# Two chunks' products in one PSUM bank, and counts of pairs in place of chunks

## The chip, the cores and the metric

One core of a Trainium2 chip. The metric is the device time of one execution in microseconds; the kernel before took 2523.21 us (median of 3 runs, 2520.03 to 2523.46).

## The reference, cut

A relational graph layer over 12,500 nodes of width 256 and 212,500 edges in 8 types, sorted by target, then an attention layer over 64 slices per head.

```python
# _L0_gnn_ref
hW = jnp.einsum('nd,rde->rne', h, weight)
msg = hW[edge_type, src]
m = jax.ops.segment_sum(msg, dst, num_segments=num_nodes)
deg = jnp.maximum(jax.ops.segment_sum(jnp.ones_like(dst, dtype=h.dtype), dst, num_segments=num_nodes), 1.0)[:, None]
return h @ sl_w.T + sl_b + m / deg
...
# _L0_ffn_ref: projections, softmax over slices, tokens, small attention, back to the rows
slice_weights = jax.nn.softmax((x_mid @ W_slice + b_slice) / temp, axis=-1)
slice_token = jnp.einsum('bhnc,bhng->bhgc', fx_mid, slice_weights)
...
out_x = jnp.einsum('bhgc,bhng->bhnc', out_slice, slice_weights)
return out_x @ W_out + b_out
...
# reference
x = x + _L0_gnn_ref(_layernorm(x, axis=-1), L0_gnn_weight, L0_gnn_sl_w, L0_gnn_sl_b, edge_index, edge_type_8, 12500)
x = x + _L0_ffn_ref(_layernorm(x, axis=-1)[None], ...)[0]
```

## The kernel before

The main pass goes through 98 tiles of 128 nodes and, beside them, 98 x 17 chunks of 128 edges. For each chunk GpSimd gathers 128 rows of 256 floats (one buffer for each of the 17 chunks of a tile), VectorE has built a 128x96 selector (type and local target; four batches of chunks per tile, the first after chunk 4), TensorE multiplies (two products of 96 columns, into one of three PSUM banks) and VectorE adds the 128x192 result to a ring of sums, `acc`, at an offset that it loads. Between the chunks each engine does its steps for tiles some periods back, in a fixed order: TensorE the "messages" (sums times type weights, a quarter each after chunks 1, 4, 7 and 11), transposes, logits and tokens; VectorE the degree, normalisation and softmax steps ahead of the addition of the same chunk number. VectorE writes the normalised tile (`s_xn`) in its step of chunk 5, and TensorE transposes it (L829) after its chunk 6. Seven tiles are a turn; the first two turns and the last are unrolled, the eleven between are a loop.

Of the kernel before, what the change touches and what calls it, by code (L numbers as in the profile page):

```python
# [6 lines left out]
ALU = mybir.AluOpType  # L7
# [8 lines left out]
P = 128  # L16
# [4 lines left out]
TILES = -(-N // P)  # L21
NP = TILES * P

CPT = -(-E // N)
LOC = 12
CHUNKS = TILES * CPT
# [13 lines left out]
BATCH = ((0, 5), (5, 9), (9, 13), (13, 17))  # L40
NB = len(BATCH)
BANKS = 3

BACK = 2
EARLY = 2
# [492 lines left out]
def main_pass(nc, scope, sb, ps, sem, passed, x, dst, typ, table, sums, mid, ident, ones, acc, idx,  # L538
# [153 lines left out]
    def tile_dve(dve, i, k, n, general=False):  # L692

        t = i if general else i * TPT + k
        turn = i
        if n == S_OWNADD:
            dve.wait_ge(own_ps, t + 1)
            nc.vector.tensor_tensor(bs[:, k, :], p_x[:, 0:D], bs[:, k, :], ALU.add).then_inc(own_ok, 1)
        if n == S_DEG:
            if general:  # L700
                dve.wait_ge(m_in, t * 16 + 16)
                nc.vector.tensor_scalar(deg[:, 0:1], m[:, D:MW], 1.0, None, ALU.max).then_inc(deg_ok, 1)
            else:
                dve.wait_ge(msg_ok, t + 1)
                nc.vector.tensor_scalar(deg[:, 0:1], p_acc[:, D:MW], 1.0, None, ALU.max).then_inc(deg_ok, 1)  # L705
            dve.wait_ge(deg_ok, t * 2 + 1)
            nc.vector.reciprocal(deg[:, 1:2], deg[:, 0:1]).then_inc(deg_ok, 1)
        if n == S_XS:

            behind(dve, sx_out[k], turn * 16)  # L710
            dve.wait_ge(own_ok, t + 1)
            dve.wait_ge(deg_ok, t * 2 + 2)
            nc.vector.scalar_tensor_tensor(out=sx[:, k, HG:ROW], in0=m[:, 0:D] if general else p_acc[:, 0:D], scalar=deg[:, 1:2],
                                           in1=bs[:, k, :], op0=ALU.mult, op1=ALU.add).then_inc(xs_ok, 1)
        if n == S_STATS:
            dve.wait_ge(xs_ok, t + 1)
            nc.vector.bn_stats(stats[:, :], sx[:, k, HG:ROW]).then_inc(stats_ok, 1)
        if n == S_AGGR:
            dve.wait_ge(stats_ok, t + 1)
            dve.sem_inc(passed, 1)  # L720
            nc.vector.bn_aggr(mv[:, :], stats[:, :]).then_inc(mv_ok, 1)
        if n == S_XN:

            behind(dve, tok_ps, t if general else t - TPT + 1)
            dve.wait_ge(rstd_ok, t + 1)
            nc.vector.tensor_scalar(xn[:, k, :], sx[:, k, HG:ROW], mv[:, 0:1], dev[:, 1:2], ALU.subtract, ALU.mult).then_inc(xn_ok, 1)


        if n == S_ADD:
            if ends(t, general) and t == TILES - 1:  # L730
                dve.wait_ge(summed, CHUNKS)
            else:
                behind(dve, ex_ok, t)
            dve.wait_ge(lg_ps, t + 1)
            nc.vector.tensor_tensor(softmax_in(t, general)[0], p_lg[:, :], bfull[:, :], ALU.add).then_inc(lg_ok, 1)
        if n == S_MIN:
            dve.wait_ge(lg_ok, t + 1)
            from_lg, to_least, _, _ = softmax_in(t, general)
            nc.vector.tensor_reduce(to_least, heads(from_lg), AX_X, ALU.min).then_inc(least_ok, 1)  # L739
        if n == S_INV:  # L740
            dve.wait_ge(ex_ok, t + 1)
            nc.vector.reciprocal(inv[:, 0, :], softmax_in(t, general)[3]).then_inc(inv_ok, 1)
        if n == S_REAL and not general and isinstance(t, int) and t == TILES - 1:

            dve.wait_ge(inv_ok, t + 1)
            nc.vector.tensor_scalar(inv[:, 0, :], inv[:, 0, :], real[:, 0:1], None, ALU.mult).then_inc(real_ok, 1)
        if n == S_SW:

            behind(dve, swT_ps, t)
            behind(dve, tok_ps, t)  # L750
            dve.wait_ge(inv_ok, t + 1)
            if not general and isinstance(t, int) and t == TILES - 1:
                dve.wait_ge(real_ok, 3)
            nc.vector.tensor_tensor(heads(sw[:, :]), heads(softmax_in(t, general)[2]), per_head(inv[:, 0, :]), ALU.mult).then_inc(sw_ok, 1)  # L754

        if n == S_SUM:
            dve.wait_ge(sum_ok, t + 1)
            dve.wait_ge(sw_ok, t + 1)
            nc.vector.tensor_tensor(sw_sum[:, :], sw_sum[:, :], sw[:, :], ALU.add).then_inc(sum_ok, 1)
# [306 lines left out]
    with nc.Block() as block:  # L1066
# [23 lines left out]
        @block.gpsimd  # L1090
        def _(pool):
            nc.gpsimd.iota(count[:, :], pattern=[[1, P]], base=0, channel_multiplier=0,  # L1092
                           allow_small_or_imprecise_dtypes=True).then_inc(consts, 1)
            nc.gpsimd.memset(eps[:, :], EPS).then_inc(consts, 1)
            nc.gpsimd.memset(real[:, :], 1.0).then_inc(real_ok, 1)
            pool.wait_ge(real_ok, 1)

            nc.gpsimd.affine_select(out=real[:, :], in_=real[:, :], compare_op=ALU.is_gt, fill=0.0, base=N - (TILES - 1) * P,
                                    pattern=[[0, 1]], channel_multiplier=-1).then_inc(real_ok, 1)
            general = pool.value_load(flag[0:1, 0:1], min_val=0, max_val=1)  # L1100
            with pool.If(general == 0):
                def turn(i, first, last):
                    for k in range(TPT):
                        p = i * TPT + k
                        if not (first and k < EARLY):
                            pool.wait_ge(idx_ok, p + 1 - EARLY)
                            pool.sem_inc(passed, 1)
                        for c in range(CPT):
                            if not (first and k == 0):

                                pool.wait_ge(summed, (p - 1) * CPT + c + 1)
                                pool.sem_inc(passed, 1)
                            pool.indirect_dma_start(  # L1113
                                out=rows[:, c, :], out_offset=None, in_=table,
                                in_offset=bass.IndirectOffsetOnAxis(ap=idx[:, k, c:c + 1], axis=0),
                            ).then_inc(gathered[c], 16)

                several(pool, TURNS, turn, 2)
            with pool.Else():
                general_pool(pool)  # L1120

        @block.scalar
        def _(act):
# [3 lines left out]
            with act.If(general == 0):  # L1127
                def lists(i, k):

                    p = i * TPT + k  # L1130
                    behind(act, summed, (p - 4) * CPT)
                    nc.scalar.activation(idx[:, k, :], srcs[:, bass.ds(p * CPT, CPT)], ACT.Copy).then_inc(idx_ok, 1)

                def clear(i, k):
# [43 lines left out]
        def _(dve):  # L1178
# [4 lines left out]
            with dve.If(general == 0):  # L1183
# [15 lines left out]
                    dve.wait_ge(folded, lap * 2 - 1)  # L1199
                    nc.vector.memset(spare, 0.0).then_inc(folded, 1)  # L1200

                def add(q, c, at, first):

                    if not first:

                        dve.wait_ge(added, q)
                    dve.wait_ge(summed, q + 1)
                    a = acc[:, :, bass.ds(at, LOC)]
                    nc.vector.tensor_tensor(a, a, p_chunk[:, c % BANKS, 0:KW].rearrange("p (a l) -> p a l", l=LOC), ALU.add).then_inc(added, 1)  # L1209

                for n in range(NB):
                    build(0, 0, n)
# [1 line left out]
                def turn(i, first, last):  # L1214
                    for k in range(TPT):
# [9 lines left out]
                        for c in range(CPT):  # L1225
                            q = p * CPT + c
                            _, at = nc.values_load_multi_w_load_instructions(
                                start_row[0:1, bass.ds(q, 1)], engines=(ENG.DVE,), min_val=0, max_val=RING - 1,
                                skip_runtime_bounds_check_because="the offsets lie inside the ring when the flag is clear")
                            for turn_, at_, off in work:  # L1230
                                tile_dve(dve, turn_, at_, off + c)
                            add(q, c, at[0], first and k == 0 and c == 0)
                            for n, (c0, c1) in enumerate(BATCH):
                                if ahead and c == c1 - 1:
                                    build(i + (k + 1) // TPT, (k + 1) % TPT, n)
# [34 lines left out]
        def _(pe):  # L1270
            pe.wait_ge(consts, 2)
            general = pe.value_load(flag[0:1, 0:1], min_val=0, max_val=1)
            with pe.If(general == 0):
                def chunk(i, k, c, first):
# [4 lines left out]
                            pe.wait_ge(built, p * NB + n + 1)  # L1279
                    pe.wait_ge(gathered[c], p * 16 + 16)  # L1280

                    back = BANKS if c >= BANKS else min(b for b in range(1, CPT) if (c - b) % CPT % BANKS == c % BANKS)
                    if not (first and k == 0 and c < BANKS):
                        pe.wait_ge(added, q - back + 1)
                    for h in range(DH):
                        e = nc.tensor.matmul(p_chunk[:, c % BANKS, h * KEYS:(h + 1) * KEYS], rows[:, c, h * P:(h + 1) * P],  # L1286
                                             spot[:, c, :], start=True, stop=True)
                    e.then_inc(summed, 1)

                def messages(i, k, n):  # L1290

# [295 lines left out]
```

## Time and profile before

| | before |
|---|---|
| time, median of 3 | 2523.21 us |
| profiled execution, its time / its span | 2520.91 us / 2519.2 us |
| TensorE busy | 2275.1 us (90%) |
| VectorE busy | 1335.9 us (53%) |
| ScalarE busy | 696.5 us (28%) |
| GpSimd busy | 1681.0 us (67%) |
| gathers L1113: busy / idle before | 1607.4 / 511.4 us |
| chunk products L1286: busy / idle before | 928.2 / 137.0 us |
| additions L1209: busy / idle before | 586.4 / 767.1 us |
| granted TensorE clock, mean | 0.986 of full |

Busy is the time in which an engine executes; idle before is what it stood still ahead of the instructions of that line. An engine that runs one instruction after another with a constant gap has idle time without waiting for anybody. In the timeline of an instruction, the brackets hold the idle time before it and what ended that time.

### The profile page before, as it was taken

The page shows a single profiled execution, that of the slowest core. Times are in us where ns is not written, and L with a number is a line of the kernel's source. Part 1 is how long each engine was busy: PE and PEld are TensorE (multiplying, and loading weights), DVE is VectorE, ACT ScalarE, POOL GpSimd, SP SyncE. Part 2 cuts the span into 40 slices and gives each one's busy share as a digit, 9 for nine tenths or more (in the row PEclk, how much of TensorE's full clock was granted, in tenths as well). Part 3 has the DMA queues.
Part 4 walks back from the last instruction along what each step waited for, and adds up shares of the span by engine and source line. Part 5 has one row for each costly group of instructions (what it writes and reads, how often), then busy time and mean ns, then how long its engine had stood idle before and what let it go on. Part 6 is the DMA issues. An engine that isn't in the chain of part 4 may idle for free. (4 is left out here: it accounts for less than half of the span.)

```text
span 2519.2 us, 50477 instructions
## 1 busy us (share of the span) xinstructions
PE 2275.1 (90%) x13306; PEld 1967.6 (78%) x13306; DVE 1335.9 (53%) x3689; ACT 696.5 (28%) x2400; POOL 1681.0 (67%) x1797
## 2 busy tenths in 40 slices
PE   1368999999999999999999999999999999998999
PEld 0257888888878888888888878888888888886788
DVE  5635555555555555555555555555555555552222
ACT  5602222323323323232233323332232233221000
POOL 0067777777777777777777777777777777750730
PEclk9999999999999999999999999999999999998999
DMA  8833444444444444444444444444444444444982
GB/s 255 256 119 114 128 133 135 137 135 136 137 137 135 136 130 137 133 135 135 136 137 137 136 138 136 137 131 135 132 135 137 136 137 137 137 109 157 354 278 76
DMA packets 169181, 372.18 MB, mean 148 GB/s; under 512 B 38098, under 2 KB 86363, under 8 KB 168861
## 3 DMA queue, kind: packets, MB, share of 16 engines
q0 software_dynamic: 79968, 218.47, 30.4%
q1 hardware_dynamic: 74781, 137.09, 16.4%
q10 hardware_dynamic: 14112, 12.85, 1.5%
q8 instruction: 140, 2.29, 0.4%
q14 instruction: 180, 1.47, 0.2%
HBM read 304.04 MB, written 64.23 MB: 146 GB/s over the span
## 5 line engine op out<-in xcount | busy, mean ns | idle before, releaser
L1113 POOL DMA_INDIRECT a_rows<-table,a_idx x1666 | 1607.4, 965 | 511.4 <-issue 359.4
L1286 PE MATMUL ap_chunk<-a_spot,a_rows 128*128 128x96 f32 x6664 | 928.2, 278 | 137.0 <-DVE acc L1209 67.6
L1286 PEld LDWEIGHTS ap_chunk<-a_spot,a_rows 128*128 128x128 f32 x6664 | 879.1, 195 | 211.1 <-issue 76.0
L1209 DVE TENSOR_TENSOR acc<-acc,ap_chunk 128x192 f32 x1666 | 586.4, 352 | 767.1 <-PE ap_chunk L1286 700.2
L1301 PE MATMUL ap_acc<-w_sb,acc 128*128 128x257 f32 x3136 | 773.5, 390 | 0.0
L1301 PEld LDWEIGHTS ap_acc<-w_sb,acc 128*128 128x128 f32 x3136 | 576.5, 194 | 69.5
L785 ACT ACTIVATE s_ex<-s_lg,s_least 128x64 f32<-128x64 f32 x776 | 258.7, 334 | 155.7 <-DVE s_least L739 155.7
L776 ACT ACTIVATE s_hT<-sp_x 128x256 f32<-128x256 f32 x98 | 37.6, 384 | 712.8 <-PE sp_x L817 712.8
L1189 DVE TENSOR_TENSOR a_spot<-a_count,keys 128x384 f32<-128x384 f32 (+1 forms) x392 | 226.0, 577 | 1.1 <-issue 1.1
L848 PEld LDWEIGHTS sp_tok<-s_xn,s_sw 128*128 128x128 f32 x784 | 149.8, 191 | 64.4 <-issue 45.4
L848 PE MATMUL sp_tok<-s_xn,s_sw 128*128 128x256 f32 x784 | 187.1, 382 | 2.9 <-DVE s_sw L754 2.9
L841 PE MATMUL sp_lg<-wxs,s_xT 128*128 128x512 f32 x392 | 187.5, 601 | 0.0
L771 ACT ACTIVATE s_xT<-sp_x 128x256 f32<-128x256 f32 x98 | 37.7, 384 | 518.7 <-PE sp_x L829 507.5
L1533 PE MATMUL op_o<-mix,o_sl 128*128 128x256 f32 x784 | 171.1, 382 | 4.3 <-PEq L1386 4.3
L1139 ACT ACTIVATE acc<-acc 128x2048 f32<-128x2048 f32 x91 | 172.6, 1897 | 7.2 <-DVE s_deg L705 7.2
L1533 PEld LDWEIGHTS op_o<-mix,o_sl 128*128 128x128 f32 x784 | 150.1, 192 | 25.1 <-issue 4.4
L1522 POOL TENSOR_TENSOR o_sl<-o_sl,o_bo 128x256 f32<-128x256 f32 x98 | 68.5, 739 | 129.4 <-POOLq L1386 93.5
L785 ACT ACTIVATION_READ_ACCUMULATOR s_ex<-s_lg,s_least 128x1 f32 x776 | 144.8, 187 | 0.0
L1551 DVE TENSOR_TENSOR o_ot<-op_o,o_sl 128x256 f32<-128x256 f32 x98 | 41.6, 425 | 134.8 <-PE op_o L1533 132.2
L841 PEld LDWEIGHTS sp_lg<-wxs,s_xT 128*128 128x128 f32 x392 | 67.6, 192 | 47.4 <-issue 47.1
L822 PE MATMUL sp_x<-slT,s_hT 128*128 128x256 f32 x392 | 104.3, 389 | 0.0
L1092 POOL IOTA a_count<- 128x128 f32 x1 | 0.2, 237 | 125.1 <-POOLq L99 125.1
(167 smaller groups left out, 1259.3 us busy)
## 6 DMA issues: line engine op xcount, KB each, us to landing
mid<-s_sx SPq DMA_DIRECT2D x98, 384.0 KB
o_sl<-mid SPq DMA_DIRECT2D x98, 384.0 KB, 6.2
a_rows<-table,a_idx POOLq DMA_INDIRECT x1666
p_x<-in_x SPq DMA_DIRECT2D x14, 896.0 KB
table<-p_hn SPq DMA_DIRECT2D x14, 896.0 KB, 8.3
s_bs<-in_x SPq DMA_DIRECT2D x98, 128.0 KB
s_hrow<-table SPq DMA_DIRECT2D x98, 128.0 KB
out<-o_ot ACTq DMA_DIRECT2D x98, 128.0 KB, 4.1
```

What stands on the lines that cost most here:

```text
L785: e = nc.scalar.activation(to_ex[:, h * G:(h + 1) * G], from_lg[:, h * G:(h + 1) * G], ACT.Exp, scale=-1.0, bias=from_least[:, h:h + 1], a ...
L822: e = nc.tensor.matmul(p_x[:, 0:D], hT[:, h, :], slT[:, h, :], start=(h == 0), stop=(h == DH - 1))
L841: e = nc.tensor.matmul(p_lg[:, :], xT[:, h, :], wxs[:, h, :], start=(h == 0), stop=(h == DH - 1))
L848: e = nc.tensor.matmul(p_tok[:, j, :], sw[:, j * P:(j + 1) * P], xn[:, k, :], start=(isinstance(t, int) and t == 0 and j % 2 == 0), stop=F ...
L1113: pool.indirect_dma_start(out=rows[:, c, :], out_offset=None, in_=table, in_offset=bass.IndirectOffsetOnAxis(ap=idx[:, k, c:c + 1], axis=0 ...
L1139: nc.scalar.activation(acc[:, :, slot(k)], acc[:, :, slot(k)], ACT.Copy, scale=0.0).then_inc(cleared, 1)
L1189: nc.vector.tensor_tensor(spot[:, c0:c1, :], count[:, 0:KEYS].rearrange("p (a n) -> p a n", a=1).to_broadcast((P, c1 - c0, KEYS)), keys[:, ...
L1209: nc.vector.tensor_tensor(a, a, p_chunk[:, c % BANKS, 0:KW].rearrange("p (a l) -> p a l", l=LOC), ALU.add).then_inc(added, 1)
L1286: e = nc.tensor.matmul(p_chunk[:, c % BANKS, h * KEYS:(h + 1) * KEYS], rows[:, c, h * P:(h + 1) * P], spot[:, c, :], start=True, stop=True)
L1301: e = nc.tensor.matmul(p_acc[:, 0:MW], acc[:, a, slot(k)], w_sb[:, a // R, a % R, 0:MW], start=(a == 0), stop=(a == PLANES - 1))
L1522: nc.gpsimd.tensor_tensor(x1, x1, bo[:, :], ALU.add).then_inc(xb_ok, 1)
L1533: m = nc.tensor.matmul(p_o[:, t % RING_O, 0:D], sl[:, k, j * P:(j + 1) * P], mix[:, j, :], start=(j == 0), stop=(j == 3))
```

## The change

Two chunks share a bank of `p_chunk`: the even one in its first 192 columns, the odd one in the next 192; chunk 16 of a tile is a pair by itself. `summed` rises once per pair (9 per tile) and no longer once per chunk (17). VectorE waits for it ahead of the even chunk alone, GpSimd's gathers wait for the pair of the tile before, and TensorE waits for a free bank once per pair, on the count of additions, which still rises by one per chunk.

```diff
--- before.py
+++ after.py
@@ -40,6 +40,8 @@
 BATCH = ((0, 5), (5, 9), (9, 13), (13, 17))
 NB = len(BATCH)
 BANKS = 3
+PAIRS = -(-CPT // 2)
+assert PAIRS % BANKS == 0 and 2 * KW <= 512
 
 BACK = 2
 EARLY = 2
@@ -728,7 +730,7 @@
 
         if n == S_ADD:
             if ends(t, general) and t == TILES - 1:
-                dve.wait_ge(summed, CHUNKS)
+                dve.wait_ge(summed, TILES * PAIRS)
             else:
                 behind(dve, ex_ok, t)
             dve.wait_ge(lg_ps, t + 1)
@@ -1108,7 +1110,7 @@
                         for c in range(CPT):
                             if not (first and k == 0):
 
-                                pool.wait_ge(summed, (p - 1) * CPT + c + 1)
+                                pool.wait_ge(summed, (p - 1) * PAIRS + c // 2 + 1)
                                 pool.sem_inc(passed, 1)
                             pool.indirect_dma_start(
                                 out=rows[:, c, :], out_offset=None, in_=table,
@@ -1128,7 +1130,7 @@
                 def lists(i, k):
 
                     p = i * TPT + k
-                    behind(act, summed, (p - 4) * CPT)
+                    behind(act, summed, (p - 4) * PAIRS)
                     nc.scalar.activation(idx[:, k, :], srcs[:, bass.ds(p * CPT, CPT)], ACT.Copy).then_inc(idx_ok, 1)
 
                 def clear(i, k):
@@ -1199,14 +1201,16 @@
                     dve.wait_ge(folded, lap * 2 - 1)
                     nc.vector.memset(spare, 0.0).then_inc(folded, 1)
 
-                def add(q, c, at, first):
+                def add(p, c, at, first):
 
                     if not first:
 
-                        dve.wait_ge(added, q)
-                    dve.wait_ge(summed, q + 1)
+                        dve.wait_ge(added, p * CPT + c)
+                    if c % 2 == 0:
+                        dve.wait_ge(summed, p * PAIRS + c // 2 + 1)
                     a = acc[:, :, bass.ds(at, LOC)]
-                    nc.vector.tensor_tensor(a, a, p_chunk[:, c % BANKS, 0:KW].rearrange("p (a l) -> p a l", l=LOC), ALU.add).then_inc(added, 1)
+                    part = p_chunk[:, c // 2 % BANKS, c % 2 * KW:(c % 2 + 1) * KW]
+                    nc.vector.tensor_tensor(a, a, part.rearrange("p (a l) -> p a l", l=LOC), ALU.add).then_inc(added, 1)
 
                 for n in range(NB):
                     build(0, 0, n)
@@ -1229,7 +1233,7 @@
                                 skip_runtime_bounds_check_because="the offsets lie inside the ring when the flag is clear")
                             for turn_, at_, off in work:
                                 tile_dve(dve, turn_, at_, off + c)
-                            add(q, c, at[0], first and k == 0 and c == 0)
+                            add(p, c, at[0], first and k == 0 and c == 0)
                             for n, (c0, c1) in enumerate(BATCH):
                                 if ahead and c == c1 - 1:
                                     build(i + (k + 1) // TPT, (k + 1) % TPT, n)
@@ -1279,13 +1283,17 @@
                             pe.wait_ge(built, p * NB + n + 1)
                     pe.wait_ge(gathered[c], p * 16 + 16)
 
-                    back = BANKS if c >= BANKS else min(b for b in range(1, CPT) if (c - b) % CPT % BANKS == c % BANKS)
-                    if not (first and k == 0 and c < BANKS):
-                        pe.wait_ge(added, q - back + 1)
+                    pair, half = divmod(c, 2)
+                    if half == 0 and not (first and k == 0 and pair < BANKS):
+
+                        pe.wait_ge(added, p * CPT + 2 * (pair - BANKS + 1) if pair >= BANKS
+                                   else (p - 1) * CPT + min(2 * (pair - BANKS + 1 + PAIRS), CPT))
                     for h in range(DH):
-                        e = nc.tensor.matmul(p_chunk[:, c % BANKS, h * KEYS:(h + 1) * KEYS], rows[:, c, h * P:(h + 1) * P],
+                        at = half * KW + h * KEYS
+                        e = nc.tensor.matmul(p_chunk[:, pair % BANKS, at:at + KEYS], rows[:, c, h * P:(h + 1) * P],
                                              spot[:, c, :], start=True, stop=True)
-                    e.then_inc(summed, 1)
+                    if half or c == CPT - 1:
+                        e.then_inc(summed, 1)
 
                 def messages(i, k, n):
```

## Rows read from the trace of the kernel before

**Rows 1.** One line's instructions, L1113: ns min/median/max, first and last start.

```profile
L1113 POOL DMA_INDIRECT a_rows<-table,a_idx x1666: 942/946/1482, 137.3 to 2251.0; - x186
```

**Rows 2.** Waits of TensorE, 300 to 2200 us: us in total, times, longest.

```profile
PE ap_chunk L1286 <- DVE acc L1209: 63.0, 90, 1.3
...
PE ap_chunk L1286 <- DMA a_rows<-table,a_idx: 9.2, 22, 1.1
```

**Rows 3.** Timeline around chunks 4 to 6: start, us, engine, line.

```profile
1209.51 1.93 PE L1301 MATMUL ap_acc<-w_sb,acc 128*128 128x257 f32 x8
...
1210.69 0.36 DVE L1209 TENSOR_TENSOR acc<-acc,ap_chunk 128x192 f32 x1 [0.22 <-DVE acc L1209]
...
1210.96 0.65 DVE L1189 TENSOR_TENSOR a_spot<-a_count,keys 128x480 f32<-128x480 f32 x1
...
1211.28 1.03 PE L1286 MATMUL ap_chunk<-a_spot,a_rows 128*128 128x96 f32 x8
1211.53 0.41 DVE L726 TENSOR_SCALAR s_xn<-s_sx,s_mv,s_dev 128x256 f32<-128x256 f32 x1
```

## The prediction

> In the main pass GpSimd sets the pace. It issues one gather per chunk, 1666 from 137.3 to 2251.0 us, so 1.27 us each or 21.6 us per tile of 17; a gather takes 0.95 us and the timeline has the same 0.30 us gap before nearly every one, whether its count is a constant or a register [rows 1]. TensorE is only just fast enough: over 1900 us (88 tiles) it waited for gathered rows 9.2 us in all, about 0.1 us per tile, and for VectorE's additions 63.0 us, 0.7 us per tile [rows 2]. The change leaves the number of gathers, products and additions alone; it changes who waits for what.
>
> Removed: a product now needs the additions five or six chunks back, not three, so the 0.7 us per tile for free banks should go.
>
> Added: the addition of an even chunk waits for the odd one's products. For chunk 4 these come after a quarter of the messages. In rows 3 the products of chunks 5 and 6 start at 1211.28, so chunk 5 is done at about 1211.8, where the addition of chunk 4 had started at 1210.69: 1.1 us later. Behind it VectorE has the build of the selectors (0.65) and then the normalised tile at 1211.53, which TensorE transposes right behind chunk 6, at 1212.3 [rows 3]. That tile would be ready at 1213.05 or later, so TensorE stands still some 1.0 us there.
>
> Sum per tile: 1.0 - 0.7 - 0.1 of slack = 0.2 us, over 98 tiles 20 us. At the start of each loop turn VectorE is behind anyway, and other order may absorb some, so I take half: 10 us more than 2523.2. The other waits for a pair, GpSimd's among them, are not binding, since GpSimd runs well under the 17 chunks ahead that its row buffers allow.
>
> The strongest way to the other side: TensorE keeps up with the gathers and the saved bank waits let it stand closer behind the last gather, which gives 2517 us.
>
> I predict 2533 us, range 2518 to 2549; chances: faster 0.14, within 0.2% 0.34, slower 0.52.

## The result and the profile after

| | before | after |
|---|---|---|
| time, median of 6 | 2523.34 us | 2535.59 us (2531.23 to 2543.37) |
| ratio | | 1.0051, 95% interval 1.0033 to 1.0069 |
| span of the profiled execution | 2519.2 us | 2531.9 us |
| TensorE / VectorE / GpSimd busy | 2275.1 / 1335.9 / 1681.0 us | 2258.4 / 1317.8 / 1669.5 us |
| instructions | 50477 | 48356 |
| granted TensorE clock, mean | 0.986 | 0.988 |

The kernel became 12.3 us slower, with some 2,100 instructions fewer and every engine above less busy. The granted clock was not lower either (0.988, before 0.986). So the time is in waits. The page of the kernel after, its groups by line (busy and mean of one, then idle time before them and what ended most of it); L1293 is the chunks' products, L831 the transpose of the normalised tile, L1115 the gather:

```profile
L1115 POOL DMA_INDIRECT a_rows<-table,a_idx x1666 | 1595.8, 958 | 526.6 <-issue 405.9
...
L1293 PE MATMUL ap_chunk<-a_spot,a_rows 128*128 128x96 f32 x6664 | 882.5, 276 | 52.2 <-DMA a_rows<-table,a_idx 30.7
...
L831 PE MATMUL sp_x<-ident,s_xn 128*128 128x128 f32 x196 | 40.2, 287 | 111.3 <-DVE s_xn L728 111.3
```

The idle time ahead of the products fell from 137.0 to 52.2 us. In its place stands a group that had almost none before: 111.3 us ahead of the transpose. The same line in the kernel before, read by itself, had one wait:

```profile
L829 PE MATMUL sp_x<-ident,s_xn x196: 271/273/445, 212.8 to 2282.5; 128*128 128x128 f32 x196
its engine sat idle before it (us, times) until:
...
  DVE s_xn L726: 4.5, 1
```

TensorE's waits of the kernel after, 300 to 2200 us (us in total, times, longest), the view of [rows 2]:

```profile
PE sp_x L831 <- DVE s_xn L728: 99.0, 88, 2.0
PE ap_chunk L1293 <- DVE acc L1213: 18.1, 10, 2.1
PE ap_chunk L1293 <- DMA a_rows<-table,a_idx: 2.2, 10, 0.3
```

Against [rows 2], the waits for additions fell from 63.0 to 18.1 us and the transpose waits 1.13 us on average in each of the 88 tiles. The 10 waits that are left are not the old ones: they stand about 152 us apart, one at the start of each loop turn, from 1.5 to 2.1 us each. The kernel before stood still at its ten turn starts in that stretch too, but longer: nine times for the selectors, 2.4 us on average, and once for 2.7 us with no releaser shown:

```profile
PE ap_chunk L1286 <- DVE a_spot L1189: 21.4, 9, 2.5
```

So within a turn the waits for free banks are gone altogether, and at a turn start a shorter wait took the place of a longer one. TensorE hardly waits for gathered rows any more (2.2 us, before 9.2): it has become the later of the two.

The order of a tile in the kernel after, the part that answers to [rows 3], from the timeline:

```profile
1237.38 1.93 PE L1309 MATMUL ap_acc<-w_sb,acc 128*128 128x257 f32 x8
...
1239.15 1.03 PE L1293 MATMUL ap_chunk<-a_spot,a_rows 128*128 128x96 f32 x8
1239.29 0.35 DVE L1213 TENSOR_TENSOR acc<-acc,ap_chunk 128x192 f32 x1
1239.87 0.35 DVE L1213 TENSOR_TENSOR acc<-acc,ap_chunk 128x192 f32 x1 [0.23 <-PE ap_chunk L1293]
1240.14 0.65 DVE L1191 TENSOR_TENSOR a_spot<-a_count,keys 128x480 f32<-128x480 f32 x1
...
1240.71 0.41 DVE L728 TENSOR_SCALAR s_xn<-s_sx,s_mv,s_dev 128x256 f32<-128x256 f32 x1
...
1241.26 0.41 PE L831 MATMUL sp_x<-ident,s_xn 128*128 128x128 f32 x2 [1.08 <-DVE s_xn L728]
```

Chunk 5's products are the first half of the 1.03 us that begin at 1239.15. The addition of chunk 4 starts right behind them, at 1239.87; then come the build and the normalised tile, ready at 1241.12, while TensorE is through chunk 6 at 1240.18 and stands still for 1.08 us. In [rows 3] the addition of chunk 4 had started 0.59 us before the products of chunk 5; here it starts 0.72 us behind their start.

The gathers and the end of the chunks in the kernel after (ns min/median/max, first and last start), the view of [rows 1]:

```profile
L1115 POOL DMA_INDIRECT a_rows<-table,a_idx x1666: 940/946/1472, 138.9 to 2256.3; - x186
...
L1293 PE MATMUL ap_chunk<-a_spot,a_rows x6664: 244/275/529, 142.8 to 2270.5; 128*128 128x96 f32 x196
```

and the products of the kernel before:

```profile
L1286 PE MATMUL ap_chunk<-a_spot,a_rows x6664: 243/275/530, 141.4 to 2256.5; 128*128 128x96 f32 x196
```

Before, the last product started 5.5 us behind the last gather (2251.0, [rows 1]); now 14.2 us behind. The last product is 14.0 us later (1.4 us of that stands already ahead of the first product), which covers the 12.7 us between the two spans. In the kernel before, TensorE waited even for the rows of the last chunk:

```profile
2256.06 0.69 PE L1286 MATMUL ap_chunk<-a_spot,a_rows 128*128 128x96 f32 x4 [0.61 <-DMA a_rows<-table,a_idx]
```

The distance between the two engines, in chunks, is in the windows of the kernel after, first for the gathers, then for the products (the stretch and its length, busy us and number of GpSimd's gathers in one, of PE's products and PEld's weight loads in the other, then clock, DMA share and GB/s; four products make a chunk):

```profile
0.00:2100.00 2100.00, 1476.00 (x1542) 0.99 0.47 141
```

```profile
0.00:2100.00 2100.00, 811.84 (x6110) 794.78 (x6111) 0.99 0.47 141
```

and of the kernel before, in the same order:

```profile
0.00:2100.00 2100.00, 1492.03 (x1546) 0.99 0.48 141
```

```profile
0.00:2100.00 2100.00, 859.40 (x6164) 813.97 (x6164) 0.99 0.48 141
```

At 2100 us 1542 gathers had begun and 6110 / 4 = 1527.5 chunks had been multiplied, a lead of 14.5, where the buffers hold 17 chunks; before it was 1546 - 6164 / 4 = 5. The lead had grown early: it was 4 in the changed kernel at 300 us, 11.8 at 900 us and 11.5 at 1500 us, against 3, 6 and 5 before.

The last gather of the kernel before had started at 2250.95 and is shown busy for 0.95 us. The Trainium skill ("Perfetto Trace Analysis", "DMA Instruction — SWDGE (GPSIMD)") says that such a span ends when the descriptors have been written, not when the data have moved. The trace agrees: the span ended at 2251.90 and TensorE, which waited for these rows, was released at 2256.06.

### The profile page after: what moved, and what is told of

It reads as the page before. It is cut to its first block and busy times, and to the rows that moved or that the text cites. A ratio compares the mean times of both kernels' runs of the same rounds, so it can differ in the third digit from the quotient of the medians.

```text
span 2531.9 us, 48356 instructions
## 1 busy us (share of the span) xinstructions
PE 2258.4 (89%) x13306; PEld 1961.9 (77%) x13306; DVE 1317.8 (52%) x3689; ACT 696.5 (28%) x2400; POOL 1669.5 (66%) x1797
## 5 line engine op out<-in xcount | busy, mean ns | idle before, releaser
L1115 POOL DMA_INDIRECT a_rows<-table,a_idx x1666 | 1595.8, 958 | 526.6 <-issue 405.9
L1293 PEld LDWEIGHTS ap_chunk<-a_spot,a_rows 128*128 128x128 f32 x6664 | 864.8, 195 | 93.0 <-issue 27.0
L1293 PE MATMUL ap_chunk<-a_spot,a_rows 128*128 128x96 f32 x6664 | 882.5, 276 | 52.2 <-DMA a_rows<-table,a_idx 30.7
L831 PE MATMUL sp_x<-ident,s_xn 128*128 128x128 f32 x196 | 40.2, 287 | 111.3 <-DVE s_xn L728 111.3
L831 PEld LDWEIGHTS sp_x<-ident,s_xn 128*128 128x128 f32 x196 | 19.9, 140 | 124.7 <-issue 124.5
```

Source lines behind the costliest of these rows:

```text
L1115: pool.indirect_dma_start(out=rows[:, c, :], out_offset=None, in_=table, in_offset=bass.IndirectOffsetOnAxis(ap=idx[:, k, c:c + 1], axis=0 ...
L1293: e = nc.tensor.matmul(p_chunk[:, pair % BANKS, at:at + KEYS], rows[:, c, h * P:(h + 1) * P], spot[:, c, :], start=True, stop=True)
```

## The experiments

Main theory: TensorE stands still at the transpose because VectorE, in its fixed order, makes the normalised tile behind the pair wait of chunk 4. Rival 1: the coarser count holds GpSimd's gathers back. Rival 2: two chunks in one bank make the products or additions themselves slower. The kernel before had a median of 2521.95 us (19 runs) beside these four runs.

**The normalised tile ahead of the pair wait**, in the changed kernel:

```diff
-    S_DEG, S_XS, S_STATS, S_AGGR, S_STD, S_XN = 14, 15, 16, 17, 18, 22
+    S_DEG, S_XS, S_STATS, S_AGGR, S_STD, S_XN = 14, 15, 16, 17, 18, 21
```

> The changed kernel, with VectorE's write of the normalised tile moved from its step of chunk 5 to its step of chunk 4, that is ahead of the addition that waits for the pair 4 and 5; all pair waits, the shared banks and the counts stay. Main theory (TensorE stands still at the transpose L831 because the normalised tile comes behind the pair wait of chunk 4): the wait of L831 for s_xn falls from 99.0 us (88 times, 300 to 2200 us) to under 10 us, GpSimd's gaps are back at 0.30 us, TensorE ends its last chunk 5 to 6 us behind the last gather's start again, and the time is 2517 to 2524 us. Rival 1 (GpSimd held back by the coarser count): unchanged, about 2535 us. Rival 2 (two chunks in one bank cost time in the products or additions themselves): unchanged, about 2535 us.

Measured: 2524.00 us, ratio to the kernel before 1.0010 (0.9995 to 1.0024). Its waits of TensorE, 300 to 2200 us:

```profile
PE ap_chunk L1293 <- DMA a_rows<-table,a_idx: 61.9, 70, 2.7
PE ap_chunk L1293 <- DVE acc L1213: 15.5, 12, 2.0
...
PE sp_x L831 <- DVE s_xn L728: 7.1, 8, 1.9
```

and its gathers and products:

```profile
L1115 POOL DMA_INDIRECT a_rows<-table,a_idx x1666: 942/946/1473, 139.0 to 2255.7; - x186
...
L1293 PE MATMUL ap_chunk<-a_spot,a_rows x6664: 243/275/529, 142.8 to 2261.8; 128*128 128x96 f32 x196
```

With the shared banks, the counts of pairs and all pair waits in place, moving one operation took the slowdown away. Both rivals fall as the main cause. (For rival 2 the page shows it too: a product took 278 ns on average before and 276 in the changed kernel, an addition 352 and 351.) The transpose's wait went from 99.0 to 7.1 us, GpSimd's longest wait for the products is back at 0.3 us, and the last product is 6.1 us behind the last gather, a little more than the 5 to 6 expected; the time lies at the upper edge of the range expected. The 0.7 us per tile that the looser banks save did not become a gain either: TensorE now waits 61.9 us for gathered rows (before 9.2), since the gathers come no faster.

**The wait of chunk 4 alone**, in the kernel before:

```diff
-                    dve.wait_ge(summed, q + 1)
+                    dve.wait_ge(summed, q + (2 if c == 4 else 1))
```

> The kernel before, with one thing of the change: VectorE's addition of chunk 4 waits until chunk 5 has been multiplied; three banks of one chunk each, counts per chunk, every other wait as before. Main theory: the transpose of the normalised tile waits about 1 us per tile as in the changed kernel, but the 0.7 us per tile of waiting for free banks is still paid, and TensorE had only 0.1 us per tile of slack: 0.9 us times 98 is 88 us at most, so 2580 to 2615 us, well above the changed kernel. Rivals 1 and 2: nothing they name is here, so 2523 us.

Measured: 2630.01 us, ratio 1.0427 (1.0404 to 1.0450), 108 us slower and above the expected range. Its waits of TensorE, 300 to 2200 us:

```profile
PE sp_x L829 <- DVE s_xn L726: 91.4, 84, 1.2
PE ap_chunk L1286 <- DVE acc L1209: 62.5, 86, 1.3
```

One of the change's waits, with nothing else of it, makes the stall at the transpose (1.09 us per wait). The wait for banks stays (62.5 us, before 63.0), as it does not in the changed kernel. The distance of two transposes of neighbouring tiles, from the timelines of the three kernels, gives the sum directly: 20.90 us before, 22.17 us here, 21.21 us in the changed kernel. The lines of the kernel before:

```profile
1212.14 0.38 PE L829 MATMUL sp_x<-ident,s_xn 128*128 128x128 f32 x2
...
1233.04 0.38 PE L829 MATMUL sp_x<-ident,s_xn 128*128 128x128 f32 x2
```

of this one, with the wait for a free bank between:

```profile
1259.83 0.41 PE L829 MATMUL sp_x<-ident,s_xn 128*128 128x128 f32 x2 [1.08 <-DVE s_xn L726]
...
1273.85 1.36 PE L1286 MATMUL ap_chunk<-a_spot,a_rows 128*128 128x96 f32 x8 [0.75 <-DVE acc L1209]
...
1282.00 0.30 PE L829 MATMUL sp_x<-ident,s_xn 128*128 128x128 f32 x1 [1.08 <-DVE s_xn L726]
```

and of the changed kernel, with no wait between the two:

```profile
1241.26 0.41 PE L831 MATMUL sp_x<-ident,s_xn 128*128 128x128 f32 x2 [1.08 <-DVE s_xn L728]
...
1262.47 0.41 PE L831 MATMUL sp_x<-ident,s_xn 128*128 128x128 f32 x2 [1.08 <-DVE s_xn L728]
```

The pair wait costs 22.17 - 20.90 = 1.27 us of a tile, and the looser banks give back 22.17 - 21.21 = 0.96 us. The expectation was too low since it took 0.9 us per tile; 1.27 - 0.1 of slack, over 98 tiles, is 115 us.

**Counts per chunk again for GpSimd and ScalarE**, in the changed kernel; VectorE still waits for pairs:

```diff
-                dve.wait_ge(summed, TILES * PAIRS)
+                dve.wait_ge(summed, CHUNKS)
...
-                                pool.wait_ge(summed, (p - 1) * PAIRS + c // 2 + 1)
+                                pool.wait_ge(summed, (p - 1) * CPT + c + 1)
...
-                    behind(act, summed, (p - 4) * PAIRS)
+                    behind(act, summed, (p - 4) * CPT)
...
-                        dve.wait_ge(summed, p * PAIRS + c // 2 + 1)
+                        dve.wait_ge(summed, p * CPT + min(c + 2, CPT))
...
-                    if half or c == CPT - 1:
-                        e.then_inc(summed, 1)
+                    e.then_inc(summed, 1)
```

> The changed kernel, but TensorE counts every chunk again (17 per tile), and GpSimd's gathers and ScalarE's lists wait for single chunks as before; banks are shared, and VectorE waits for both chunks of a pair ahead of the even one as in the change. Main theory: as the changed kernel, 2531 to 2540 us, with the wait of L831 near 99 us. Rival 1 (GpSimd held back by the coarser count): back to 2523 us. Rival 2: 2535 us.

Measured: 2537.04 us, ratio 1.0059 (1.0036 to 1.0083), as the changed kernel. TensorE's wait at L831 is there in full:

```profile
PE sp_x L831 <- DVE s_xn L728: 102.1, 88, 2.8
```

and GpSimd's longest wait for the products is that of the changed kernel, 2.1 us:

```profile
POOL a_rows L1115 <- PE ap_chunk L1293: 159.0, 489, 2.1
```

The coarse count does not matter to GpSimd and ScalarE; what costs the time is that VectorE waits for the second chunk of the pair.

**The control: the same move in the kernel before** (22 to 21 in the same line).

> The kernel before, with the same move of the normalised tile from VectorE's step of chunk 5 to that of chunk 4: the control for the run that moves it in the changed kernel. Main theory: in the kernel before that wait was hidden and GpSimd's gathers set the pace, so no difference, 2520 to 2525 us. If the move were worth 12 us by itself, whatever the waits, this would be 2511 us.

Measured: 2526.57 us, ratio 1.0013 (1.0000 to 1.0026). That is 1.6 us above the range expected. The move brings nothing where there is no pair wait, so it is no gain of its own that happened to cover the loss. The run gives a second comparison as well: with the tile early in both, the change takes the kernel from 2526.57 to 2524.00 us, 2.6 us or 0.1%, which is within the spread of either (2519.01 to 2530.53, 2520.66 to 2531.26).

Not tried: shared banks with waits per chunk. The Trainium skill ("PSUM — Partial Sum Buffer", "PSUM bank collisions raise a hardware error") says that two engines may not access one bank in the same 32 partitions at once, whatever the columns. No run here shows such a collision. By that rule the addition of an even chunk has to wait for the odd one's products once the two share a bank.

## Why the prediction was right, and where it was not

Forecast were 2533 us; measured were 2535.59 us, against 2523.34 before. The main cause: VectorE's addition of chunk 4 has to wait for the products of chunk 5, and VectorE, which works in a fixed order, makes the normalised tile (the input of TensorE's transpose) only behind it. TensorE needs that tile after chunk 6 and stood still for it 99.0 us in 88 tiles, 1.13 us each on average, where it had not waited before. With the normalised tile alone moved ahead of that addition, the changed kernel took 2524.0 us against 2522.0 of the kernel before (ratio 1.0010, 0.9995 to 1.0024), down from 2535.6 (ratio 1.0051). With the wait of chunk 4 for chunk 5 alone put into the kernel before, and its banks left as they were, that kernel took 2630.0 us.

- **GpSimd's gathers set the pace and TensorE is only just fast enough: right.** It is why a saving on TensorE is worth nothing and a loss is worth what exceeds the slack. With the normalised tile moved ahead in the changed kernel, TensorE's waits for gathered rows were 61.9 us (9.2 in the kernel before, both from 300 to 2200 us) and the time was that of the kernel before. So the rival that forecast 2517 us, TensorE standing closer behind the last gather, did not come about even there: its last product started 6.1 us behind the last gather, against 5.5 in the kernel before.
- **The looser banks give back 0.7 us per tile: right in mechanism, too small.** The waits for additions fell from 63.0 us (90 times) to 18.1 us (10 times, one at the start of each loop turn). By the distance of two transposes of neighbouring tiles the relief was 0.96 us (22.17 with the old banks and the stall, 21.21 with the new ones and the stall).
- **The pair wait costs some 1.0 us at the transpose: right for the wait, too small for the tile.** The wait was 1.13 us on average, and 1.08 us in the tiles shown; but the tile became 22.17 - 20.90 = 1.27 us longer on TensorE. The chain was as told: chunk 5's products, addition of chunk 4, build, normalised tile, transpose.
- **Sum 0.2 us per tile, half of 20 us taken: right in direction, the number came near by luck.** Tile against tile the change costs 21.21 - 20.90 = 0.31 us of TensorE's time, as the forecast's 1.0 - 0.7 = 0.3 us; but that agreement is luck, since both terms were some 0.3 us too small (1.27 for 1.0, 0.96 for 0.7) and the two misses cancelled. Less 0.1 of slack, over 98 tiles, that is 21 us, and 12.3 us were measured. The prediction had named the start of the loop turn as the reason to take half, but priced nothing there; that half came near is luck too. Part of the difference is in the traces. At the start of a loop turn TensorE of the kernel before waited 2.4 us for the selectors (21.4 us in 9 waits), and that of the changed kernel 1.8 us for an addition (18.1 us in 10). That is 0.6 us per turn, or some 6 us over the eleven turns, an estimate. No run takes the rest apart.
- **"The other waits for a pair are not binding", GpSimd's among them: right as to the cause, wrong as a statement on the trace.** From 300 to 900 us GpSimd's gap was never over 0.3 us, but from 900 to 2200 us single waits for the products reached 2.1 us. TensorE had fallen so far behind that the gathers ran into their 17 buffers: at the end of such a wait at 1228.7 us, 860 gathers had begun and 3380 / 4 = 845 chunks had been multiplied, 15 apart (at 2100 us 14.5, before the change 5). By the waits in the diff, counts of pairs let the gather of an even chunk run 15 ahead, counts per chunk 16. That GpSimd waits so long is a consequence of the stall and not the cause: with GpSimd and ScalarE back on counts per chunk in the changed kernel such waits were as long (2.1 us) and it took 2537.0 us.

The waits of GpSimd in the kernel after, in the two stretches (900 to 2200 us last):

```profile
POOL a_rows L1115 <- PE ap_chunk L1293: 26.5, 87, 0.3
...
POOL a_rows L1115 <- PE ap_chunk L1293: 65.8, 185, 2.1
```

and the wait at 1228.7 us:

```profile
1228.74 0.94 POOL L1115 DMA_INDIRECT a_rows<-table,a_idx  x1 [1.06 <-PE ap_chunk L1293]
```

## What to carry to other kernels

When two steps come to share a buffer, the earlier one's consumer waits for the later one, and so does everything that stands behind it in that engine's order. Look along that order for what another engine needs soon, and put it ahead of the new wait: here one step earlier was worth 11.6 us (2535.6 to 2524.0). And before looser waits are bought on an engine, ask which engine sets the pace: with gathers at a fixed 1.25 us each, 0.7 us per tile saved on TensorE only turned into waiting for rows.

## What the runs showed of the hardware

- An indirect gather of 128 rows keeps GpSimd busy for 0.946 us (median) with a gap of 0.30 us before it, and this hardly depends on the wait ahead of it: the median was 0.946 us in all six kernels of this study, with counts per pair or per chunk. Some 2,100 instructions fewer (50477 to 48356) shortened neither.
- Where two engines run at nearly one pace (21.6 us per tile for the gathers over the whole pass, 20.9 for TensorE's tiles within a loop turn), a loss of 0.3 us per tile on the second moved the time by 0.5%, and one of 1.27 us by 4.3%.
